# Router logits as extra columns of the z and output products, and the routing steps of a hybrid attention, state-space and expert kernel moved

## The diff under test

The router's weights become eight more columns of the z product's weights (giving XR after a scaling by the token's own norm) and, multiplied once at the start with W_out, eight more columns of the output product's weights. For each finished tile LR = output's extra columns x the gate norm + XR; the logits of a batch are LR x rstd + (mean terms) x the column sums of the router's weights. The transposes of XA, the copies to VT and the logits products go. The prefix sums go to free columns of the output product's bank (pb) instead of pc, and come ahead of the output product of step 2. The softmax starts in step 7 of the batch before, and the small routing operations of VectorE stand one at a time between other dependent operations. VectorE's row maximum (NM) stands ahead of the convolution taps, ScalarE's exp (PR) ahead of XN in all but the first batch, TensorE's product with V ahead of the transposes of XN. The scatters are grouped otherwise.

```diff
-        wz, wx = sb("wz", [P, DI + H]), sb("wx", [P, 3 * P])
+        wz, wx = sb("wz", [P, DI + H + E]), sb("wx", [P, 3 * P])
-        wo = sb("wo", [P, 2, C])
+        wo = sb("wo", [P, 2, C + E])
...
 TensorE
-            def rows_of_x(base, grp):
-                upto(pe, "xa_ready", base, 4 * grp - 12)
-                for j in range(4):
-                    last = nc.tensor.transpose(pc[:, P * j:P * j + P], XA[:, 0, 4 * grp + j, 0:C], ident[:])
-                last.then_inc(s("vT_ps"), 4)
-            def logits(base):
-                upto(pe, "vT_ready", base, -NT)
-                for j in range(NT):
-                    last = mm(pc[:, 256 + E * j:256 + E * j + E], VT[:, P * j:P * j + P], rT[:], start=True, stop=True, skip_group_check=True)
-                last.then_inc(s("logits_ps"), NT)
...
-                    mm(pb[:, 0:DI + H], XNT[:, 0:P], wz[:], start=True, stop=True).then_inc(s("z_ps"), 1)
+                    mm(pb[:, 0:DI + H + E], XNT[:, 0:P], wz[:], start=True, stop=True).then_inc(s("z_ps"), 1)
...
-                    if i == 1 and there(base, -2 * NT):
-                        upto(pe, "lg_ready", base, -NT)
-                    if i == 3 and there(base, -2 * NT):
-                        upto(pe, "places_read", base, -NT)
...
+                if there(base, o):
+                    upto(pe, "pt_act", base, o + 1)
+                    upto(pe, "xdt_ready", base, k + 1)
+                    upto(pe, "gT_ready", base, k + 1)
+                    upto(pe, "t_ready", base, o)
+                    for j in range(NT):
+                        last = mm(pa[:, 0:C], PT[:, P * j:P * j + P], V[:, j, :], start=j == 0, stop=j == NT - 1)
+                    last.then_inc(s("o_ps"), 1)
                 if front_a:
                     ...  # transposes of XN
-                if routes:
-                    upto(pe, "y2_ready", base, e + 1)
-                    rows_of_x(base, 0)
-                if there(base, o):
-                    ...  # the product with V stood here
+                if i == 2 and there(base, -2 * NT):
+                    upto(pe, "onehot_ready", base, -NT)
+                    upto(pe, "yT_ready", base, e + 1)
+                    mm(pb[:, 2 * P + 2 * E:2 * P + 2 * E + NT * E], trib[:], OHS[:].rearrange("p a b -> p (a b)"), start=True, stop=False, skip_group_check=True)
+                    for j in range(NT):
+                        ...
+                    last.then_inc(s("places_ps"), NT)
                 if there(base, e):
                     upto(pe, "yT_ready", base, e + 1)
                     for m in range(2):
-                        last = mm(pb[:, 0:C], YT[:, m, :], wo[:, m, :], start=m == 0, stop=m == 1)
+                        last = mm(pb[:, 0:C + E], YT[:, m, :], wo[:, m, :], start=m == 0, stop=m == 1)
...
 ScalarE
+                if i == 7 and there(base, -NT):
+                    ...
+                    normed(base - NT, [0, 1, 2])
                 if i == 1 and there(base, -2 * NT):
-                    upto(act, "lsub_ready", base, -NT)
-                    A(PB[:], LG[:], ACT.Exp).then_inc(s("pexp_ready"), NT)
+                    normed(base - 2 * NT, [3, 4, 5])
                 if there(base, i):
                     ...  # PR
+                if front_a and base > 0:
+                    ...  # XN, which stood ahead of PR
-            def rows_of_x(base, grp):
-                upto(act, "vT_ps", base, 4 * grp - 12)
-                A(VT[:, 512 * grp:512 * grp + 512], pc[:], ACT.Copy).then_inc(s("vT_ready"), 4)
...
+                if i == 0 and there(base, -2 * NT):
+                    upto(act, "rstd2_ready", base, -NT)
+                    normed(base - 2 * NT, [6, 7])
                 if i == 7 and there(base, -NT):
+                    upto(act, "lsub_ready", base, 0)
+                    A(PB[:], LG[:], ACT.Exp).then_inc(s("pexp_ready"), NT)
...
 GpSimd
-            SPREAD = {(3, 3): (0, 1), (4, 1): (2,), (4, 2): (3,), (5, 1): (4,), (5, 2): (5,), (6, 1): (6,), (6, 2): (7,),
-                      (7, 1): (8,), (7, 2): (9,), (7, 3): (10,), (0, 1): (11,), (0, 2): (12,), (0, 3): (13,), (1, 1): (14,), (1, 2): (15,)}
+            SPREAD = {(3, 3): (0, 1), (4, 2): (2, 3), (5, 2): (4, 5, 6, 7), (7, 2): (8, 9, 10), (0, 2): (11, 12), (1, 2): (13, 14, 15)}
...
 VectorE
+            def logits(base):
+                routing[base - NT] = Steps(dve, "route_steps", base, -NT, NT, 4)
+                upto(dve, "rstd2_ready", base, 0)
+                tt(LG[:], LR[:], bc(rs2[:, 1, :]), ALU.mult)
+                routing[base - NT].did(tt(SA[:], bc(rs2[:, 3, :]), RB[:, None, :].broadcast_to([P, NT, E]), ALU.mult))
...
                 if decays:
                     ...  # cumulative sums; the taps conv(2, m) follow
-                if i == 1 and routes:
-                    below_max(base)
-                if i == 2 and routes:
-                    one_hots(base)
-                if i == 3 and routes:
-                    places(base)
                 if there(base, i):
                     ...  # NM, now ahead of the taps conv(2, m)
...
                         stt(SZ[:, fslot, j, :], TZ[:, j, :], 1.0, bank[:, 0:DI], ALU.add, ALU.mult).then_inc(s("sz_ready"), 1)
+                        ts(XR[:, (fb + j) % NT, :], bank[:, DI + H:DI + H + E], st[:, fpar, 6, j:j + 1], st[:, fpar, 6, 2 + j:3 + j], ALU.mult, ALU.mult)
...
+                if i == 2 and routes:
+                    upto(dve, "out_ps", base, e + 1)
+                    places(b)
                 if there(base, e):
                     upto(dve, "out_ps", base, e + 1)
                     ...
+                    stt(LR[:, e % NT, :], pb[:, C:C + E], RY[:, 1, 0:1], XR[:, e % NT, :], ALU.mult, ALU.add)
...
-                if i == 0 and routes:
-                    upto(dve, "logits_ps", base, -NT)
-                    if front_b:
-                        upto(dve, "cum_ps", base, fb + 2)
-                    v.tensor_copy(LG[:], pc[:, 256:256 + NT * E].rearrange("p (j w) -> p j w", j=NT)).then_inc(s("lg_ready"), NT)
```

More of the change, by code:

```diff
@@ L328, in step @@
                 front_a, front_b = i % 2 == 1 and there(base, fa), i % 2 == 0 and there(base, fb)
-                decays, routes = i % 2 == 1 and there(base, d), i == 0 and there(base, -2 * NT)
+                decays = i % 2 == 1 and there(base, d)
                 par, half = (k // 2) % 2, k % 2
@@ L414, in step @@
                     pe.wait_ge(s("setup"), 1)
+                if base == 0 and i == 5:
+                    pe.wait_ge(s("woT_ready"), 1)
+                    for m in range(2):
+                        mm(pd[:, 256 + E * m:256 + E * m + E], SQ[:, P * m:P * m + P], rT[:], start=True, stop=True, skip_group_check=True)
+                    mm(pd[:, 256 + 2 * E:256 + 3 * E], ones[:], rT[:], start=True, stop=True, skip_group_check=True).then_inc(s("woR_ps"), 1)
+                if there(base, o):
[6 more added lines that the diff above has]
+                    last.then_inc(s("o_ps"), 1)
                 if front_a:
@@ L442, in step @@
                     upto(pe, "c3_ready", base, d + 2)
+                    if base == 0 and i == 5:
+                        pe.wait_ge(s("woR_ready"), 1)
                     upto(pe, "st_ready", base, k)
@@ L445, in step @@
                     nc.tensor.transpose(pd[:, :].bitcast(bf16)[0:48, 0:P], C3[:].rearrange("p a b c -> p (a b c)"), identb[:]).then_inc(s("ct3_ps"), 2)
[L446 to L454, removed]
                 if i == 0 and there(base, 0):
@@ L458, in step @@
                     project_v()
+                if base == 0 and i == 4:
+                    upto(pe, "u_ready", base, 2)
+                    for m in range(2):
+                        last = nc.tensor.transpose(pd[:, P * m:P * m + P], wo[:, m, 0:C], ident[:])
+                    last.then_inc(s("woT_ps"), 1)
                 if i in (4, 6) and there(base, NT):
@@ L594, in step @@
                         A(TZ[:, j, :], (pb, pd)[j][:, 0:DI], ACT.Tanh).then_inc(s("tz_ready"), 1)
[L595 to L598, removed]
-                if i == 1 and there(base, -2 * NT):
-                    upto(act, "lsub_ready", base, -NT)
-                    A(PB[:], LG[:], ACT.Exp).then_inc(s("pexp_ready"), NT)
+                if i == 7 and there(base, -NT):
+                    upto(act, "rstd2_first", base, 0)
+                    if base == NT:
+                        act.wait_ge(s("zt_saved"), 32)
+                    else:
+                        act.wait_ge(s("scattered0"), base * 16 - 16 * NT)
+                    normed(base - NT, [0, 1, 2])
+                if i == 1 and there(base, -2 * NT):
+                    normed(base - 2 * NT, [3, 4, 5])
+                if front_a and base == 0:
+                    upto(act, "norm_ready", base, fa + 2)
+                    upto(act, "xnT_ps", base, fa)
+                    for j in range(2):
```

(130 more changed lines are left out.)

174 lines of the change are left out of this document (79 added, 95 removed).

## The computation

```python
x = conv_attention(x)                    # per image: softmax(q q^T) v, scaled, plus x
t = tokens(x)
xln = ln_t(t)                            # (t - mean) / sqrt(var + eps)
t = t + (xln + mamba(xln))               # xn = rmsnorm(xln); z, xBC, dt = xn @ W_in^T
                                         # y = rmsnorm(scan(...) * silu(z)); y @ W_out^T
u = ln_t(t)
logits = u @ router_w.T                  # 8 experts
probs = softmax(logits); top 2, shares renormalized
t = t + sum over the two experts of share * w2[e] @ (silu(w1[e] u) * (w3[e] u))
```

## Where the time went without the edit

| | us |
|---|---|
| median of 3 runs | 1251.98 (1251.58 to 1255.26) |
| the profiled execution's own time | 1254.9 |
| its span | 1253.1 |
| TensorE busy, of it | 1087.5 (87%) |
| VectorE busy | 838.7 (67%) |
| ScalarE busy | 749.1 (60%) |
| GpSimd busy | 601.2 (48%) |

### Profiler output for the unedited kernel

How to read it: one execution, slowest core, us unless ns; L and a number is a source line. 1 busy time by engine, 2 the same in 40 slices (tenths; PEclk the granted TensorE clock), 3 DMA queues, 4 the chain that set the end, 5 groups by cost and what they waited for, 6 DMA issues and landing times.

```text
span 1253.1 us, 29985 instructions
## 1 busy us (share of the span) xinstructions
PE 1087.5 (87%) x8464; PEld 1002.5 (80%) x8465; DVE 838.7 (67%) x2844; ACT 749.1 (60%) x1885; POOL 601.2 (48%) x860
## 2 busy tenths in 40 slices
PE   3899999999999999999999999866089999999940
PEld 2689888888888888888988888765089999999940
DVE  3487887878887888888788787772534444444434
ACT  1577676767667677667666676642146666666520
POOL 7123442565466546456456446636524444444430
PEclk9999999999999999999999999886589999999975
DMA  7100000001001001000100000000222222222249
GB/s 217 32 1 27 10 2 26 18 11 43 6 23 39 8 20 35 14 22 12 38 18 14 22 8 12 16 7 26 54 51 63 63 63 63 61 62 63 59 127 304
DMA packets 73175, 55.21 MB, mean 44 GB/s; under 512 B 9797, under 2 KB 67693, under 8 KB 73069
## 3 DMA queue, kind: packets, MB, share of 16 engines
q1 hardware_dynamic: 55437, 32.15, 9.6%
q0 software_dynamic: 8448, 17.45, 4.3%
q10 hardware_dynamic: 9184, 4.33, 1.2%
HBM read 31.21 MB, written 23.22 MB: 43 GB/s over the span
## 4 chain that ended last, share of the span: by engine, by line
PE 52%; DVE 14%; POOL 13%; issue 12%; ACT 6%; DMA 3%; SPq 1%; POOLq 0%; DVEq 0%; another core or an unknown queue 0%; ACTq 0%
PE pX L522 7%; PE pY L527 7%; PE pc L377 5%; PE pa L433 4%; PE pb L535 4%; PE pd L535 4%; POOL rows_by_expert L898 3%; DVE CV L1022 3%; PE pY L339 2%; ACT PR L606 2%; POOL st L880 2%; DVE NM L1043 2%; PE pc L381 1%; PE pa L388 1%; PE pX L309 1%
## 5 line engine op out<-in xcount | busy, mean ns | idle before, releaser
L910 POOL DMA_INDIRECT results_by_choice<-YE,DIX x136 | 130.2, 957 | 170.2 <-ACT YE L716 134.1
L1259 DVE TENSOR_TENSOR V<-XT,pY 128x384 f32<-128x384 f32 x136 | 75.4, 555 | 140.5 <-ACT XT L707 119.7
L898 POOL DMA_INDIRECT rows_by_expert<-XA,SL x128 | 142.5, 1113 | 38.0 <-issue 28.1
L377 PEld LDWEIGHTS pc<-XDT,M 128*128 128x128 f32 x1024 | 129.2, 199 | 17.6 <-issue 13.1
L1022 DVE SCALAR_TENSOR_TENSOR CV<-XBC,cw,CV 128x256 f32<-128x256 f32 x288 | 140.6, 541 | 0.1
L377 PE MATMUL pc<-XDT,M 128*128 128x64 f32 x1024 | 126.8, 279 | 10.4 <-DVE OFF L1000 9.7
L433 PE MATMUL pa<-V,PT 128*128 128x128 f32 x1024 | 128.2, 279 | 3.6 <-DVE XDT L1079 3.6
L841 POOL TENSOR_TENSOR YG<-Y,SZ 128x256 f32<-128x256 f32 x64 | 46.4, 725 | 173.4 <-DVE Y L1064 171.2
L433 PEld LDWEIGHTS pa<-V,PT 128*128 128x128 f32 x1024 | 120.0, 192 | 9.5 <-issue 5.4
L522 PE MATMUL pX<-TA,XBC 128*128 128x128 f32 (+1 forms) x816 | 114.3, 276 | 1.3 <-ACT XBC L703 0.7
L527 PE MATMUL pY<-TA,XBC 128*128 128x128 f32 (+1 forms) x816 | 113.3, 275 | 0.0
(11 more groups left out here) (251 smaller groups left out, 2867.7 us busy)
## 6 DMA issues: line engine op xcount, KB each, us to landing
GX<-rows_by_expert SPq DMA_DIRECT2D x136, 65.0 KB
XT<-in_xT_dram SPq DMA_DIRECT2D x8, 512.0 KB, 4.2
X<-in_x_dram SPq DMA_DIRECT2D x16, 256.0 KB, 3.0
W<-results_by_choice SPq DMA_DIRECT2D x8, 512.0 KB, 8.7
out_dram<-T ACTq DMA_DIRECT2D x8, 512.0 KB, 7.3
results_by_choice<-YE,DIX POOLq DMA_INDIRECT x136
rows_by_expert<-XA,SL POOLq DMA_INDIRECT x128
W<-in_w1T_dram SPq DMA_DIRECT2D x1, 1364.0 KB
```

The costliest lines, as they stand in the source:

```text
L377: mm(pc[:, 64 * h:64 * h + 64], M[:, h, :], XDT[:, e % 2, HD * h:HD * h + 64], start=h == 0, stop=False, skip_group_check=True)
L898: g.indirect_dma_start(xg, bass.IndirectOffsetOnAxis(ap=SL[:, j // NT, j % NT:j % NT + 1], axis=0), XA[:, j // NT, j % NT, :], None).then_ ...
L910: g.indirect_dma_start(yg, bass.IndirectOffsetOnAxis(ap=DIX[:, j, :], axis=0), YE[:, j, :], None).then_inc(s(f"ye{j}_scattered"), 16)
```

## Timing with the edit

Change in run time: -3.0%.

| | before | after |
|---|---|---|
| median, us | 1252.82 (4 runs, 1251.58 to 1255.26) | 1216.53 (4 runs, 1215.12 to 1218.86) |
| ratio to before, 95% interval | | 0.9704 [0.9679, 0.9729] |
| span of the profiled execution, us | 1253.1 | 1214.8 |
| TensorE busy, us | 1087.5 | 1060.8 |
| VectorE busy, us | 838.7 | 838.7 |

The account below looks back on a forecast made before the run. TensorE was taken to set the pace where the change acts, latency at the pipeline's end. Six routed batches at 3.2 us (19 us) plus 7 us at the end made 26 us, so 1226 us, range 1210 to 1243 us.

Parts of the forecast that it names:

- TensorE sets the pace, so removed work is removed time, 2.7 us a batch: Routed batches: eight logits products (1.95 us) and two groups of four transposes (about 0.45 us each) leave TensorE, saving 2.7 us.
- The wait for the reading of the prefix sums: TensorE waits until VectorE has read the scan's bank, some 1.2 us a batch; with another bank that wait goes.
- 0.7 us against: Routed batches: cost of sixteen small VectorE operations, a few wider columns and a possible wait for later one-hots, taken as 0.7 us.
- Net 3.2 us a batch: Net gain for each of six routed batches in full swing, 19 us in all.
- may add a little or take it: Row maximum and exp ahead of taps and norm: a little gained or lost, no size given.
- The end of the pipeline, 7 us: Last output product to first final scatters, 22.7 us: norming, transposes, copies and logits leave it, an estimated 7 us gain.
- The rival: Scatter bursts and operations wedged between softplus steps delay YG and running state; TensorE waits longer, near 1260 us; slower: chance 0.07.

## Review

### Why the direction and the time held, and the terms did not

The main cause: in full swing TensorE sets the pace, and a routed batch fell from 101.04 to 95.77 us, as TensorE was busy 3.4 us less (96.99 to 93.62) and idle 1.9 us less (4.05 to 2.15). Two parts of the change, put back together, undo this. TensorE lost eight transposes and eight narrow products a batch: with that work alone put back, a batch took 98.42 us, 2.65 more. And the engines serve TensorE in another order (VectorE's row maximum ahead of the convolution taps, ScalarE's exp ahead of the norm, TensorE's product with V ahead of the transposes of XN): with the old order alone put back, a batch took 98.86 us, 3.09 more. With both back it took 100.94 us and the kernel 1252.4 us, ratio 0.9995 [0.9973, 1.0017] to the kernel before.

The first part shows in both kernels: the removed work stands in the trace of before with 2.7 us a batch. Of the second the runs show what the order is worth to the new kernel; what of the old kernel's time it took away is less plain. TensorE's waits in the five batches 2 to 6 (what waited, for whom: us in total, times, longest), before the change:

```profile
PE pb L411 <- POOL YG L841: 7.5, 5, 1.8
PE pc L377 <- DVE OFF L1000: 5.3, 5, 1.1
PE pd L363 <- DVE ST L1189: 2.2, 6, 0.4
PE pa L433 <- DVE XDT L1079: 0.9, 5, 0.2
```

after it:

```profile
PE pd L353 <- DVE ST L1259: 6.4, 10, 1.3
PE pb L397 <- POOL YG L839: 0.9, 5, 0.2
```

and after it with the old order put back:

```profile
PE pa L421 <- DVE XDT L1100: 8.8, 14, 1.1
PE pd L353 <- DVE ST L1253: 6.9, 10, 1.5
PE pb L397 <- POOL YG L833: 3.3, 10, 0.9
```

So what went from a batch was 1.3 us of waiting for the gate product YG and 1.1 us for the reading of the prefix sums (OFF), against 0.8 us more for the running state ST; the old order brings back above all a wait for XDT, which in routed batches the kernel before hardly had. Also, TensorE was busy 1.4 us longer in each of the three batches of the kernel before in which the granted clock was 0.98, and after the change it is 1.00 in all. In the batch that routes nothing the sides agree: XDT was waited for 1.3 us before and not after, and 1.5 us with the old order back, which was worth 1.1 of the 1.4 us gained there.

- **TensorE sets the pace, so removed work is removed time, 2.7 us a batch.** Right, in mechanism and size: 2.65 us. The parts as written, 1.95 us and twice 0.45, add up to 2.85; from start to start the products hold TensorE for 1.81 us, and so the sum is 2.7. It held because TensorE's idle time of about 2 us a batch did not take the work in: with the work put back TensorE waited for the running state 6.4 us over the five batches, as without it.
- **The wait for the reading of the prefix sums, 1.2 us a batch, goes with another bank.** The wait was there (5.3 us over five batches) and went, but another bank was not needed for it. With the sums in the old bank and read ahead of the row maximum a batch took 96.00 us, 0.2 more than after the change. Read behind the row maximum and the taps, it took 100.91: TensorE stood 3.00 us and then worked at a granted clock of 0.57. The reading place was the term; the new bank with a late reading was not tried. The Trainium skill, "PSUM — Partial Sum Buffer", section "Engine vs sequencer instructions", calls VectorE's queue strictly first in, first out and says that matmuls start in program order; by that rule a reading behind long operations holds every later matmul, and the trace agrees with its 3.00 us.
- **0.7 us against for the added VectorE operations and later one-hots.** Not measured by itself. VectorE has 18 more instructions a batch and no more busy time (83.7 us before, 82.9 after). The kernel with products and order undone, but bank, reading place and spread routing kept, has the period of the kernel before; so what these brought and what they cost about cancel there, though the wait for the prefix sums is gone from it.
- **Net 3.2 us a batch.** This is the step that failed: 5.3 were measured. The term put at nothing is the order of row maximum, exp and norm, of which the forecast said that it "may add a little or take it": undone in the new kernel it costs 3.1 us a batch. Left out as well were the wait for the gate product, 1.3 us a batch less by the traces, and the clock's falls behind the logits products. The trace of before held a sign of the order: batch 1 routes nothing and still left TensorE idle 3.3 us of 95.75, and after the change 1.3 of 94.38.
- **The end of the pipeline, 7 us.** 2.4 were measured. The chain did get shorter, but VectorE then waited 5.53 us for scatters of the batch before, eight of which GpSimd had still to issue when the last output product ended. With those moved into earlier steps the stretch took 14.6 us and not 20.3: 8 us below before, near the forecast 7. The forecast shortened one chain and did not ask what stood beside it.
- **The rival, that bursts of scatters and wedged operations make TensorE wait, at 1260 us.** It did not happen in this form: the wait for the gate product fell, and only that for the running state rose, from 2.2 to 6.4 us over five batches. But it was near. The same routing operations in lumps gave 1243.67 us, a batch 4.9 us more; all moves undone with the new arithmetic kept gave 1263.12 us, above the kernel before.

The measured total lay 10 us below the forecast one, and within its range in part by luck, as misses of both signs met. By span the kernel gained 38.3 us where 26 were forecast: the five whole routed batches gave 10.3 us more than their 16, the sixth with the run-out 5.3 more than its 3.2, the batch that routes nothing 1.4, and the end 4.6 less than its 7. What stays open: which of the moves within the order (row maximum, exp, product with V, TR) brings it, which move took away the wait for the gate product, and what the products alone would bring in the places of the kernel before, which was not tried.

### What to carry to other kernels

When one engine sets the pace, count two things: the work that leaves it, which here came back one for one, and the order in which the other engines serve it, which was worth as much to the new kernel and took no work away. Short operations are not free because they are short: the routing's operations of 0.2 to 0.4 us cost 4.9 us a batch more in lumps, some of them where VectorE was about to release TensorE, than in the gaps between dependent operations. When a part is put back to see its worth, compare the waits with those of the kernel before and not only the times: the same period came about here by other waits. And when a chain at the end is shortened, look for what ends next beside it before booking its whole length.

### What the runs showed of the hardware

- **A wait on TensorE can be paid twice.** With the prefix sums read late, behind an idle 3.00 us of TensorE, the granted clock was 0.57 over the next 8 us, a mix of the levels of 1.2 and 2.4 GHz, and the scan product took 2.94 us in place of 1.89. In the kernel before the clock fell without any idle time just ahead of it: from 401.35 us eight transposes took 1.47 us in place of 1.04, and the first of the scores 0.78 in place of 0.48, behind 6 us in which TensorE shows as busy throughout, about the last two with the narrow logits products. The busy time by stretch, of the kernel before (stretch, length, then busy us of TensorE, its weight loads, VectorE, ScalarE, GpSimd, then the granted clock, the DMA share and GB/s):

```profile
395.00:401.00 6.00, 6.00 (x52) 5.67 (x51) 3.68 (x13) 2.82 (x7) 3.61 (x5) 1.00 0.42 134
401.00:405.20 4.20, 4.20 (x20) 3.63 (x20) 1.87 (x7) 3.16 (x7) 2.84 (x7) 0.60 0.11 43
```

  It fell so in batches 2, 4 and 6, each time right behind the logits products, and not in 3 and 5, behind the same products. Such products put back into the kernel after the change did not bring it: 1.00 in all five batches. What made it fall there stays open.
- **VectorE and GpSimd hold each other up.** In the kernel with the lumps a tap of 0.48 us took 2.15 us while GpSimd issued a scatter and then added to X for 1.28 us; the taps of that place (shortest, median, longest ns):

```profile
L1059 DVE SCALAR_TENSOR_TENSOR CV<-XBC,cw,CV x3: 470/480/2151, 385.9 to 386.7; 128x256 f32<-128x256 f32 x3
```

  In the kernel before, the same three taps took 2.97 us beside the same addition. The Trainium skill, "SBUF — State Buffer", section "SBUF: two separate sides", says that the two share a port pair under an exclusive lock, which a VectorE operation with two SBUF inputs takes against a GpSimd operation that reads SBUF. The tap has two, and the trace agrees in that the tap ends 0.3 us behind the addition, from 387.25 to 388.53 us. By the Trainium skill, in the same section, the port goes to whoever starts first, for the whole instruction; here the slowed tap's record starts at 386.67 us, 0.6 us ahead of the addition's, so which took it first is not shown. It isn't the scatter: after the change such taps took 1.27 us for three beside scatters, while VectorE's SX, which also has two inputs, took 1.60 us in place of 0.95 beside the addition. So a delay of 1 us can grow by where it pushes an operation.
